# A cross-attention and mixture-of-experts layer on one core: first scores by chunk, queries ahead of heads in slot four, and routing in three segments instead of two

## The chip, the cores and the metric

The kernel runs on one core of a Trainium2 chip. The metric is the device time of one execution in microseconds (us). A core has five engines with queues of their own, which run in order and wait for each other by semaphores: TensorE (PE, matrix products), VectorE (DVE), ScalarE (ACT), GpSimd (POOL) and SyncE (SP, which here only issues DMAs). Matrix products land in PSUM, which has eight banks; everything else lies in SBUF.

## The reference

The input `x` and the context `ctx` are both (8, 256, 256): 8 batches of 256 tokens of width 256.

```python
x = x + xattn(layernorm(x), ctx, ctx, Wq, bq, Wk, bk, Wv, bv, Wo, bo)     # 16 heads of 16
x = x + moe(layernorm(x), ...)
# xattn: Qf, Kf = fft(Q), fft(K);  scores = abs(Qf @ Kf^T) / 4;  softmax(scores) @ V;  @ Wo.T + bo
# moe: logits = h @ router_w.T + router_bias; the 2 best of 16 experts, softmax of the two logits as weights
#      out = sum_k w_k * (silu(h @ gate_k) * (h @ up_k)) @ down_k   +   shared expert of hidden width 256
```

## The kernel before

All arithmetic is float32. **Attention.** The two 8-row halves of each head are folded so that a head's score is one product of queries with masked keys (`k_head`, made by POOL from `k_t` with `head_mask`). A batch has 8 *slots* `i` (unit `u = i // 2` of four heads, tile `i % 2`). Slots are pipelined over batches: in slot `(b, i)` PE makes the transposed scores of batch `b` and the untransposed scores of batch `b + 1`, three double banks (`SCORE_SLOTS`) going round. The untransposed ones only serve to find each row's maximum (`take_max` on DVE, L958; `turn_max`, then SP spreads it through DRAM, `spread_max`, into `all_max`). The transposed ones go through `take_abs` (ACT, L1116), `less_max` (DVE L947, or POOL L889 in slots 1, 3 and 5), and `take_exp` (ACT, L1125), and then PE multiplies them with the values: uses `o0` to `o3` (L1258). DVE transposes these back (L1021), and `normalise_heads` divides (L974, L976) and turns them to `o_t`.

**Small work between the slots.** `PLAN` lists, for each slot, what PE does after the scores: `p_x` (transposes of the normalised input, L1219), `p_k0/1`, `p_q0/1`, `p_v0/1` (projections, L1225), `o0..o3`, `f_out0/1` (output projection), `f_h` (transposes of the second layer norm), `f_router` (logits). All of these share two PSUM banks in turn, in the order of the plan: each use waits until the use two places ahead of it has been read (`misc_read`). `PROLOGUE` holds the first uses of batch 0. The loop starts with `b = -1`, in which only scores of batch 0 are made.

**First layer norm.** `stats_1(n)` on DVE (L934, L939) and `layernorm_1(n)` on POOL (`coefficients`, L848 to L854: four tiny instructions) work on groups of batches, `LN1_GROUPS`; ACT applies them (`normalise_1`, L1135).

**Last batch and routing.** Batch 7 has lists of its own: `LAST_BATCH`, then `CHAIN` (with the shared expert's uses `g0..g3` and `d0`, `d1` of four blocks), and `DVE_CHAIN` and `ACT_CHAIN` for what the other engines do. Routing works in `SEGMENTS`: batches 0 to 4, and batches 5 to 7. For a segment, `largest` and `choose` find the two experts of each token, the use `rank` counts on PE, and `place` writes each token's rows in `sorted_rows` to `pos`. POOL then scatters each of the 16 tiles of 128 tokens twice by an indirect DMA (`sort`, L543): first for its best expert, then, after the row number in it was changed (L556) and the first have landed, for its second (`first`, `second`). Between them POOL computes the second layer norms' coefficients of batches 6 and 7 (`layernorm_2`). `visits` turns the counts into 47 blocks of 128 rows.

**Experts.** When all scatters have landed, SP reads the 47 blocks (L526), and PE, ACT and DVE work through them (`pe_experts`, L694 to L726). At the end the rows are gathered and combined.

## Time and profile before

| | |
|---|---|
| time, median of 3 runs | 364.64 us (364.57 to 365.34) |
| the profiled execution's own time | 363.71 us |
| its span | 361.9 us |
| mean granted clock of PE | 0.964 of full |
| PE busy | 315.1 us (87%) |
| DVE busy | 250.2 us (69%) |
| ACT busy | 214.3 us (59%) |
| POOL busy | 194.0 us (54%) |

The span is what the trace covers; 1.8 us of the execution's own time lie outside it. Rows of the trace have the start in us from the span's start, the busy time in us, the engine, the line of the kernel, the operation, output <- inputs, sizes and count, and in square brackets the idle time before it on its engine with what ended it. A float32 matmul leaves two records: x8 are four matmuls. PE at 87% does not mean that PE sets the time everywhere: the end of each stretch has to be read from its waits.

### The profile page before, as it was taken

To read this page: it belongs to the slowest core of one execution; us is meant where nothing else is said; L and a number is where in the kernel's file an instruction comes from. 1 tells how busy PE (TensorE), PEld (TensorE's weight loads), DVE (VectorE), ACT (ScalarE), POOL (GpSimd) and SP (SyncE) were. 2 spreads that over 40 slices of the span, in tenths; PEclk is the share of its full clock that TensorE was granted. 3 is DMA by queue.
4 is the path that set the end of the run, shared out by engine and by line. 5 is a ranking of instruction groups with operands and counts; after the bars stand their busy time and mean duration, and the time that the engine had idled before them with its cause. 6 is when DMAs were issued, how large, how long until landed. Compare 5 with 4: busy or idle time off the path is not lost.

```text
span 361.9 us, 6981 instructions
## 1 busy us (share of the span) xinstructions
PE 315.1 (87%) x2241; PEld 211.0 (58%) x2241; DVE 250.2 (69%) x553; ACT 214.3 (59%) x378; POOL 194.0 (54%) x201
## 2 busy tenths in 40 slices
PE   3789989998999999998888599898899999999840
PEld 2445555655656655655455345654688888887430
DVE  1498889999997988988899776462243434344197
ACT  2426888898797888886776864211255555554300
POOL 3543757366566483566354787757055656566300
PEclk9899999999999999999898699999999999999995
DMA  6803653641745327209332122257444545441296
GB/s 192 268 1 134 199 165 132 196 155 34 232 147 168 106 111 234 117 32 321 117 119 76 74 92 77 95 202 246 118 145 147 166 141 158 141 143 58 69 382 246
DMA packets 37314, 53.87 MB, mean 149 GB/s; under 512 B 7450, under 2 KB 30109, under 8 KB 35232
## 3 DMA queue, kind: packets, MB, share of 16 engines
q1 hardware_dynamic: 33488, 44.77, 37.7%
q0 software_dynamic: 3792, 8.66, 6.9%
q8 instruction: 19, 0.31, 0.4%
q14 instruction: 15, 0.12, 0.1%
HBM read 40.16 MB, written 15.21 MB: 153 GB/s over the span
## 4 chain that ended last, share of the span: by engine, by line
PE 55%; DVE 19%; ACT 11%; issue 7%; POOL 4%; DMA 2%; SPq 1%; DVEq 0%; POOLq 0%; ACTq 0%
PE ps L1225 15%; PE ps L705 11%; PE ps L1343 6%; PE ps L726 6%; PE ps L1258 5%; DVE neg_max L958 4%; ACT z L1116 4%; PE ps L1370 4%; POOL sorted_rows L543 3%; PE ps L694 3%; ACT z L1125 2%; DVE o_norm L976 2%; DVE z L947 2%; DVE w_gu L641 2%; DVE x L610 2%
## 5 line engine op out<-in xcount | busy, mean ns | idle before, releaser
L958 DVE TENSOR_REDUCE neg_max<-ps 128x4 f32<-128x1024 f32 x64 | 77.2, 1212 | 12.7 <-PE ps L1358 4.0
L889 POOL TENSOR_TENSOR z<-z,all_max 128x1024 f32<-128x1024 f32 x22 | 54.8, 2490 | 55.1 <-ACT z L1116 55.0
L1116 ACT ACTIVATE z<-ps 128x1024 f32<-128x1024 f32 x60 | 61.3, 1021 | 22.1 <-PE ps L1343 20.7
L1343 PE MATMUL ps<-q_t,k_head 32*128 32x256 f32 x448 | 64.4, 405 | 6.5 <-ACT z L1116 4.4
L1125 ACT ACTIVATE z<-z 128x1024 f32<-128x1024 f32 x60 | 63.2, 1054 | 7.7 <-DVE z L947 5.0
L583 POOL DMA_INDIRECT y_dram<-xn,ids x47 | 46.2, 984 | 39.9 <-issue 28.9
L1370 PE MATMUL ps<-k_head,q_t 32*128 32x512 f32 x224 | 64.1, 648 | 0.0
L1343 PEld LDWEIGHTS ps<-q_t,k_head 32*128 32x128 f32 x448 | 38.9, 186 | 27.7 <-ACT z L1116 15.2
L705 PE MATMUL ps<-w_gu,xn_t 128*128 x188 | 48.5, 380 | 0.0
L947 DVE TENSOR_TENSOR z<-z,all_max 128x1024 f32<-128x1024 f32 x38 | 47.1, 1241 | 1.3 <-DMA all_max<-max_dram 0.7
L593 DVE TENSOR_TENSOR k_t<-ps,k_t 128x128 f32<-128x128 f32 x47 | 13.7, 291 | 45.6 <-ACT k_t L660 45.6
L543 POOL DMA_INDIRECT sorted_rows<-h_all,pos x32 | 34.2, 1069 | 13.2 <-issue 7.2
L1258 PE MATMUL ps<-z,v_one 128*32 128x256 f32 x480 | 33.4, 399 | 4.1 <-issue 1.9
L705 PEld LDWEIGHTS ps<-w_gu,xn_t 128*128 128x128 f32 x188 | 32.1, 190 | 2.6
L655 ACT ACTIVATE xn_t<-ps 128x256 f32<-128x256 f32 x47 | 18.0, 383 | 22.8 <-PE ps L694 22.8
L726 PE MATMUL ps<-w_d,hid_t 128*128 x94 | 28.3, 383 | 1.0 <-DVE xn L605 1.0
L1225 PE MATMUL ps<-h_t,sh_gu 128*128 128x512 f32 x64 | 29.1, 597 | 0.0
L660 ACT ACTIVATE k_t<-ps 128x128 f32<-128x128 f32 x47 | 13.0, 277 | 23.3 <-PE ps L705 23.3
L1258 PEld LDWEIGHTS ps<-z,v_one 128*32 128x32 f32 x480 | 13.5, 112 | 20.6 <-issue 9.8
L1225 PE MATMUL ps<-ctx_t,wk 128*128 128x256 f32 x64 | 18.6, 423 | 5.3 <-DMA head_mask<-in_head_mask 5.3
L872 POOL TENSOR_TENSOR k_head<-k_t,head_mask 128x512 f32<-128x512 f32 x16 | 21.2, 1343 | 3.2 <-ACT k_t L1161 3.2
L1225 PE MATMUL ps<-wo,o_t 128*128 128x256 f32 x64 | 18.7, 419 | 2.5 <-DVE o_t L981 2.5
(141 smaller groups left out, 512.3 us busy)
## 6 DMA issues: line engine op xcount, KB each, us to landing
all_max<-max_dram SPq DMA_DIRECT2D x16, 1024.0 KB, 4.8
ctx_t<-sorted_rows SPq DMA_DIRECT2D x47, 136.0 KB, 2.3
w_gu<-y_dram SPq DMA_DIRECT2D x8, 512.0 KB, 6.6
sorted_rows<-clear_tile SPq DMA_DIRECT2D x17, 136.0 KB, 2.2
x<-in_x SPq DMA_DIRECT2D x8, 256.0 KB, 5.9
ctx_t<-in_ctx_t SPq DMA_DIRECT2D x8, 256.0 KB, 5.2
w_gu<-in_gate SPq DMA_DIRECT2D x4, 512.0 KB, 6.4
w_gu<-in_up SPq DMA_DIRECT2D x4, 512.0 KB, 7.7
```

The costliest lines, as they stand in the source:

```text
L583: nc.gpsimd.indirect_dma_start(y_dram, bass.IndirectOffsetOnAxis(ap=ids[:, v:v + 1], axis=0), y_rows[v % RING], None, bounds_check=PAIRS - ...
L705: last = nc.tensor.matmul(ps_gu[v % 2][:, 0:2 * EH], rows_t[:, v % 2, c * P:c * P + P], w_gu[:, bass.ds(e, 1), c, :].rearrange("p o n -> p ...
L726: nc.tensor.matmul(ps_y, hid_t[:, v % 2, :], w_d[:, bass.ds(e, 1), :].rearrange("p o n -> p (o n)"), start=True, stop=True).then_inc(y_ful ...
L889: nc.gpsimd.tensor_tensor(z_tile(b, u, kt), z_tile(b, u, kt), all_max[:, u // 2, u % 2, :], ALU.add).then_inc(less_max_done[1], 1)
L947: nc.vector.tensor_tensor(z_tile(b, u, kt), z_tile(b, u, kt), all_max[:, u // 2, u % 2, :], ALU.add).then_inc(less_max_done[0], 1)
L958: nc.vector.tensor_reduce(neg_max[:, g, 8 * hp:8 * hp + 8].rearrange("p (j t) -> p j t", t=ST)[:, :, t], src.rearrange("p r (m k) -> p (r ...
L1116: nc.scalar.activation(z_tile(b, u, kt), ps_slot[SLOT_AT["t", b, i] % SCORE_SLOTS].rearrange("p r n -> p (r n)"), ACT.Abs).then_inc(abs_do ...
L1125: nc.scalar.activation(z_tile(b, u, kt), z_tile(b, u, kt), ACT.Exp, scale=SCALE).then_inc(probs_done, 1)
L1225: last = nc.tensor.matmul(dst, weights, moving, start=(k == 0), stop=(k == KT - 1))
L1258: last = nc.tensor.matmul(dst[SLOT * j:SLOT * j + SLOT, 0:S], v_one[:, b % 2, kt, head_of(u, j), :], z_tile(b, u, kt)[:, j * S:j * S + S], ...
L1343: last = nc.tensor.matmul(dst[:, r, m * S:m * S + S], k_head[at, b % QK, m, g, kt * P:kt * P + P], q_t[at, b % QK, g, :], start=True, stop ...
L1370: last = nc.tensor.matmul(dst[:, r, :].rearrange("p (m k) -> p m k", m=2), q_t[at, b % QK, g, t * P:t * P + P], k_head[at, b % QK, :, g, : ...
```

## The change

1. **Front.** `PROLOGUE` is reordered so that `p_x` stands between `p_k0` and `p_k1`; ACT normalises batch 0 before it waits for the key weights; POOL masks the keys of batch 0 in two halves (`mask_first_k`), and PE begins the first scores when half 0 of queries and keys is there, with `p_q1` behind them. PE first runs `WARM_UP = 9` matmuls on constants. `load_x(2)` goes ahead of `wv`, and the loads of `x` for batches 4 to 7 behind the output weights.
2. **First layer norm.** Six groups instead of four. Three stay ahead of the loop, three are moved into it, at slots (0, 1), (0, 5) and (1, 5), on DVE and POOL.
3. **Slot four.** `p_q1` stands ahead of `o0`.
4. **Routing.** Three segments: batches 0 to 4, 5 and 6, and 7. `SCATTERS` lists the order of POOL's scatters. `layernorm_2(6)` moves ahead of the eighth scatter. `f_h` and `f_router` of batch 5 move into `LAST_BATCH`; `d0` of block 0 and the second `rank` come earlier in `CHAIN`, and ACT normalises batch 6 first.

```diff
-SEGMENT_BATCHES = (5, 8)
+SEGMENT_BATCHES = (5, 7, 8)
...
+SCATTERS = [("first", 0, 0), ("first", 0, 1), ("second", 0, 0), ("second", 0, 1), ("first", 1, 0), ("first", 1, 1), ("second", 1, 0),
+            ("first", 2, 0), ("first", 2, 1), ("second", 1, 1), ("second", 2, 0), ("second", 2, 1)]
...
-LN1_GROUPS = [range(0, 1), range(1, 2), range(2, 4), range(4, 8)]
+LN1_GROUPS = [range(0, 1), range(1, 2), range(2, 3), range(3, 4), range(4, 6), range(6, 8)]
+LN1_AT = {(0, 1): 3, (0, 5): 4, (1, 5): 5}
...
-    [("o0", 0), ("p_q1", 2)],
+    [("p_q1", 2), ("o0", 0)],
...
-PROLOGUE = [("p_k0", 0), ("p_k1", 0), ("p_x", 0), ("p_q0", 0), ("p_q1", 0)]
+PROLOGUE = [("p_k0", 0), ("p_x", 0), ("p_k1", 0), ("p_q0", 0), ("p_q1", 0)]
+WARM_UP = 9
...
                 for t in HALVES[s][half]:
+                    if t == HALVES[0][1][2]:
+                        layernorm_2(B - 2)
                     sort(t, 0, first_out[s][half])
...
+            number = 1
+            for which, s, half in SCATTERS:
+                if which == "first":
+                    if half == 0:
+                        pool.wait_ge(h_ready, SEGMENT_BATCHES[s])
+                        pool.wait_ge(pos_done, s + 1)
+                    first(s, half)
+                else:
+                    number += 1
+                    second(s, half, number)
...
                     if i == 7 and b >= 1:
                         layernorm_2(b - 1)
+                    if (b, i) in LN1_AT:
+                        layernorm_1(LN1_AT[b, i])
...
             less_max(B - 1, FIRST_ORDER[5])
+            misc_read_of("f_router", B - 3)
             misc_read_of("o0", B - 1)
...
+            normalise_1(0)
             act.wait_ge(k_w_in, 48)
             evacuate("p_k0", 0)
+            evacuate("p_x", 0)
             evacuate("p_k1", 0)
-            normalise_1(0)
-            evacuate("p_x", 0)
...
+                if n == 4:
+                    evacuate("f_h", B - 3)
...
+            pe.wait_ge(set_up, 4)
+            for _ in range(WARM_UP):
+                nc.tensor.matmul(ps[:, 0, :].rearrange("p (a n) -> p a n", a=4), ones_bf[:, :], ones_bf[:, :].unsqueeze(1).to_broadcast([P, 4, P]),
+                                 start=True, stop=True)
             pe.wait_ge(k_w_in, 48)
-            for name, b in PROLOGUE:
+            for name, b in PROLOGUE[:-1]:
...
+                        if i % 4 == 0:
+                            first_queries_keys(i // 4)
                         if i % 2 == 0:
                             first_scores(FIRST_ORDER[i:i + 2])
+                        if i == 0:
+                            shared_use(*PROLOGUE[-1])
```

PE's queue at the program's start, before (`ctx_t,wk` are key projections, `ident,xn` transposes, `xn_t,wq` query projections, `k_head,q_t` scores):

```order
L1225 MATMUL ps<-ctx_t,wk 128x256 x4
L1219 MATMUL ps<-ident,xn 128x128 x4
L1225 MATMUL ps<-xn_t,wq 128x256 x4
L1358 MATMUL ps<-k_head,q_t 128x512 x4
L1219 MATMUL ps<-ident,xn 128x128 x4
```

And in the changed kernel:

```order
L1403 MATMUL ps<-ones_bf 128x512 x9
L1246 MATMUL ps<-ctx_t,wk 128x256 x2
L1240 MATMUL ps<-ident,xn 128x128 x4
L1246 MATMUL ps<-ctx_t,wk 128x256 x2
L1246 MATMUL ps<-xn_t,wq 128x256 x2
L1384 MATMUL ps<-k_head,q_t 128x512 x4
L1246 MATMUL ps<-xn_t,wq 128x256 x2
L1240 MATMUL ps<-ident,xn 128x128 x4
```

The first scores stand two projections sooner, and the second half of the queries stands between them and batch 1's transposes.

POOL's queue around slots 1 to 3 of batch 0, before (`k_head<-k_t` is the mask of batch 2's keys, `z<-z,all_max` is `less_max`):

```order
L881 TENSOR_TENSOR x<-x,bo 128x256 x2
L889 TENSOR_TENSOR z<-z,all_max 128x1024
L872 TENSOR_TENSOR k_head<-k_t,head_mask 128x512 x2
L889 TENSOR_TENSOR z<-z,all_max 128x1024 x2
```

And in the changed kernel:

```order
L896 TENSOR_TENSOR x<-x,bo 128x256 x2
L904 TENSOR_TENSOR z<-z,all_max 128x1024
L856 TENSOR_TENSOR ln_var<-ln_mv,eps_tile 128x2
L858 TENSOR_TENSOR ln_rstd<-ln_var,minus_half 128x2
L860 TENSOR_TENSOR ln_var<-ln_mv,ln_rstd 128x2
L862 TENSOR_TENSOR ln_shift<-zeros,ln_var 128x2
L887 TENSOR_TENSOR k_head<-k_t,head_mask 128x512 x2
L904 TENSOR_TENSOR z<-z,all_max 128x1024 x2
```

The layer norm of batch 3 now stands between the `less_max` of slot 1 and that of slot 3.

PE's queue in the last batch, before, from `f_out1` of batch 6 to `g0` (`misc_read0` and `misc_read1` are the reads of the two shared banks):

```order
L1225 MATMUL ps<-wo,o_t 128x256 [waits o_t_done,misc_read1]
L1225 MATMUL ps<-wo,o_t 128x256
L1258 MATMUL ps<-z,v_one 32x256 [waits misc_read1,probs_done,misc_read0]
L1258 MATMUL ps<-z,v_one 32x256 x7
L1258 MATMUL ps<-z,v_one 32x256 [waits probs_done,misc_read1]
L1258 MATMUL ps<-z,v_one 32x256 x7
L1225 MATMUL ps<-h_t,sh_gu 128x512 [waits misc_read0,misc_read1,abs_done]
```

And in the changed kernel:

```order
L1246 MATMUL ps<-wo,o_t 128x256 [waits o_t_done,misc_read0]
L1246 MATMUL ps<-wo,o_t 128x256
L1246 MATMUL ps<-rw,h_t 128x16 [waits misc_read0,misc_read1]
L1246 MATMUL ps<-rw,h_t 128x16 x3
L1279 MATMUL ps<-z,v_one 32x256 [waits misc_read1,probs_done,misc_read0]
L1279 MATMUL ps<-z,v_one 32x256 x7
L1279 MATMUL ps<-z,v_one 32x256 [waits probs_done,misc_read1]
L1279 MATMUL ps<-z,v_one 32x256 x7
L1246 MATMUL ps<-h_t,sh_gu 128x512 [waits misc_read0,misc_read1,abs_done]
```

`f_router` of batch 5 has moved in between, so that `o1` of batch 7 now takes the bank which `f_router` filled.

## Rows read from the trace of the kernel before

**Rows 1.** Stretches: length, busy by engine, PE's clock, DMA share, GB/s.

```profile
5.00:8.00 3.00, 2.71 (x6) 2.18 (x7) 0.00 (x0) 0.47 (x1) 1.00 (x3) 1.00 0.66 210
11.00:15.00 4.00, 3.26 (x8) 2.53 (x8) 1.78 (x9) 1.07 (x2) 2.89 (x8) 0.58 1.04 372
...
60.00:100.00 40.00, 37.75 (x347) 23.75 (x344) 37.81 (x54) 33.32 (x45) 23.14 (x24) 1.00 0.44 140
```

**Rows 2.** Timeline of PE up to the first slot of batch 0.

```profile
5.29 3.41 PE L1225 MATMUL ps<-ctx_t,wk 128*128 128x256 f32 x8 [5.29 <-DMA head_mask<-in_head_mask]
10.34 0.63 PE L1219 MATMUL ps<-ident,xn 128*128 128x128 f32 x4 [1.64 <-ACT xn L1135]
11.74 3.58 PE L1225 MATMUL ps<-xn_t,wq 128*128 128x256 f32 x8 [0.78 <-ACT xn_t L1156]
15.94 1.14 PE L1358 MATMUL ps<-k_head,q_t 32*128 32x512 f32 x8 [0.61 <-issue]
17.01 0.65 PE L1219 MATMUL ps<-ident,xn 128*128 128x128 f32 x4
17.50 1.98 PE L1225 MATMUL ps<-ctx_t,wk 128*128 128x256 f32 x8
...
24.11 1.14 PE L1358 MATMUL ps<-k_head,q_t 32*128 32x512 f32 x8 [1.64 <-DVE neg_max L958]
...
29.78 0.48 PE L1343 MATMUL ps<-q_t,k_head 32*128 32x256 f32 x2 [0.47 <-ACT v_one L1166]
```

**Rows 3.** Timeline of the other engines in the same stretch.

```profile
5.96 0.19 POOL L854 TENSOR_TENSOR ln_shift<-zeros,ln_var 128x2 f32<-128x2 f32 x1
...
9.11 1.08 ACT L1135 ACTIVATE xn<-x,ln_shift,ln_rstd 128x256 f32<-128x256 f32 x2
...
15.36 0.47 ACT L1164 ACTIVATE q_t<-ps,bq 128x256 f32<-128x256 f32 x1 [1.00 <-PE ps L1225]
...
19.47 2.70 DVE L934 BATCH_NORM_STATS2 ln_tiles<-x 128x6 f32<-128x256 f32 x8
```

**Rows 4.** Timelines of POOL and ACT: batch 0, and one layer norm.

```profile
40.09 2.35 POOL L889 TENSOR_TENSOR z<-z,all_max 128x1024 f32<-128x1024 f32 x1
...
72.64 0.20 POOL L848 TENSOR_TENSOR ln_var<-ln_mv,eps_tile 128x2 f32<-128x2 f32 x1 [3.13 <-DVE ln_mv L999]
...
73.97 0.19 POOL L854 TENSOR_TENSOR ln_shift<-zeros,ln_var 128x2 f32<-128x2 f32 x1
...
42.49 1.05 ACT L1125 ACTIVATE z<-z 128x1024 f32<-128x1024 f32 x1
```

**Rows 5.** Timeline of DVE: the same division beside POOL's work and alone.

```profile
79.87 2.63 DVE L976 TENSOR_TENSOR o_norm<-o_blocks,inv_sum 128x512 f32<-128x512 f32 x1
...
103.81 0.69 DVE L976 TENSOR_TENSOR o_norm<-o_blocks,inv_sum 128x512 f32<-128x512 f32 x1
```

**Rows 6.** Timelines of PE, POOL and ACT around slot four, index three.

```profile
107.90 1.07 PE L1258 MATMUL ps<-z,v_one 128*32 128x256 f32 x16 [0.53 <-issue]
...
109.65 2.35 POOL L889 TENSOR_TENSOR z<-z,all_max 128x1024 f32<-128x1024 f32 x1
...
112.13 1.05 ACT L1125 ACTIVATE z<-z 128x1024 f32<-128x1024 f32 x1
...
87.25 0.66 PE L1219 MATMUL ps<-ident,h_all 128*128 128x128 f32 x4 [0.91 <-DVE o_blocks L1021]
```

**Rows 7.** Timelines of DVE, POOL and PE, last batch to the experts' start.

```profile
211.98 1.19 DVE L947 TENSOR_TENSOR ctx_t<-ctx_t,all_max 128x1024 f32<-128x1024 f32 x1
...
238.02 0.96 POOL L543 DMA_INDIRECT sorted_rows<-h_all,pos  x1 [2.86 <-DVE pos L459]
...
253.30 3.69 PE L1225 MATMUL ps<-sh_d,z 128*128 128x256 f32 x16 [0.95 <-DVE z L1030]
...
257.77 0.41 PE L694 MATMUL ps<-ident,ctx_t 128*128 128x128 f32 x2 [0.77 <-DMA ctx_t<-sorted_rows]
```

**Rows 8.** The chain that ended last, where the scatters end.

```profile
252.30 2.42 DMA sorted_rows<-h_all,pos
```

More of the change, by code:

```diff
@@ L379, in program @@
         visits_made = sem("visits_made")
-        first_out = [[sem(f"first_out{s}{half}") for half in range(2)] for s in range(2)]
+        first_out = [[sem(f"first_out{s}{half}") for half in range(2)] for s in range(len(SEGMENTS))]
         second_out = sem("second_out")
@@ L514, in sp_experts @@
             tiles = {}
-            for s in range(2):
+            for s in range(len(SEGMENTS)):
                 for half in range(2):
@@ L548, in first, with second @@
                 for t in HALVES[s][half]:
+                    if t == HALVES[0][1][2]:
+                        layernorm_2(B - 2)
                     sort(t, 0, first_out[s][half])
-            def second(s, half, between=None):
+            def second(s, half, number):
                 tiles = HALVES[s][half]
@@ L556, in second @@
                 nc.gpsimd.tensor_copy(h_all[:, at, D:D + 1].bitcast(U32), pair_number[:, 1, at].unsqueeze(2)).then_inc(numbered, 1)
-                pool.wait_ge(numbered, 2 + 2 * s + half)
+                pool.wait_ge(numbered, number)
                 for t in tiles:
-                    if t == tiles[-1] and between is not None:
-                        layernorm_2(between)
+                    if t == HALVES[0][0][-1]:
+                        layernorm_2(B - 1)
                     sort(t, 1, second_out)
-            pool.wait_ge(pos_done, 1)
             pool.wait_ge(numbered, 1)
-            pool.wait_ge(h_ready, SEGMENT_BATCHES[0])
-            for half in range(2):
-                first(0, half)
-            layernorm_2(B - 2)
-            second(0, 0, B - 1)
-            second(0, 1)
-            pool.wait_ge(h_ready, B)
-            pool.wait_ge(pos_done, 2)
-            for half in range(2):
-                first(1, half)
-            for half in range(2):
-                second(1, half)
+            number = 1
[8 more added lines that the diff above has]
+                    second(s, half, number)
         def pool_experts(pool):
@@ L799, in _ @@
             load_ctx(1)
+            load_x(2)
             sp.dma_start(wv[:, :, :], split_rows("wv")).then_inc(v_w_in, 16)
[L801 removed]
+            load_ctx(2)
             load_x(3)
[L803 to L805 removed]
             sp.dma_start(wo[:, :, :], split_rows("wo")).then_inc(out_w_in, 16)
@@ L810, in _ @@
             sp.dma_start(rb[:, :], a["rb"].to_broadcast([P, E])).then_inc(out_w_in, 16)
+            for b in range(4, B):
+                load_x(b)
             spread_max(0, 0)
@@ L865, in layernorm_2, with mask_first_k @@
                 coefficients(b, slice(0, ST), ln_mv, ln_var, ln_rstd, ln_shift, ln2_stats, ln2_link, ln2_coeff)
+            def mask_first_k(g):
+                read(pool, f"p_k{g}", 0)
+                for m in range(2):
+                    last = nc.gpsimd.tensor_tensor(k_head[:, 0, m, g], k_t[:, g, :], head_mask[:, m:m + 1].to_broadcast([P, S]), ALU.mult)
+                last.then_inc((first_masked, k_masked)[g], 1)
             def mask_k(b):
@@ L893, in _ @@
             pool.wait_ge(k_w_in, 48)
-            mask_k(0)
+            mask_first_k(0)
             layernorm_1(1)
-            for n in range(2, len(LN1_GROUPS)):
-                layernorm_1(n)
+            mask_first_k(1)
+            layernorm_1(2)
             def number_rows():
@@ L1062, in misc_reads @@
                     misc_read_of(name, at)
-            for n in range(len(LN1_GROUPS) - 1):
+            for n in range(LN1_FIRST):
                 stats_1(n)
```

46 lines of the change are left out of this document (24 added, 22 removed).

## The prediction, made before the changed kernel ran

> **What bounds the kernel now.** I read the table of stretches first. No single engine sets the time: between 60 and 100 us PE is busy 37.75 and DVE 37.81 of 40 us [rows 1], and the three engines around the softmax take turns. So the change has to be read at its own four places.
>
> *The front* [rows 2, 3]. The timeline of PE is a chain without slack. The key projections start at 5.29, when the last of the key constants lands. Only then does ACT evacuate them and normalise batch 0 (9.11; no idle time in brackets, so it waited for nothing but its own queue, while POOL's coefficients were ready at 5.96 + 0.19 = 6.15). Transposes follow at 10.34, both query projections at 11.74, ACT's second evacuation at 15.36, and the first scores at 15.94. After them PE waits once more: 1.64 us ahead of 24.11, for DVE, which at 19.47 spends 2.70 us on eight layer-norm statistics for batches 4 to 7. The first slot of batch 0 starts at 29.78, and everything later hangs on it.
>
> *PE's clock in it.* Eight records took 3.41 us at 5.29, 3.58 at 11.74, and 1.98 at 17.50 [rows 2]: the first two ran at 1.2 GHz, the third at 2.4. The clock column has 0.58 for 11 to 15 us but 1.00 for 5 to 8, where the durations say otherwise [rows 1]; I go by the durations.
>
> *Slot four* [rows 6]. In the steady batches PE waits 0.53 us ahead of `o0`, whose last probabilities are just coming.
>
> *The end of routing* [rows 7, 8]. POOL idles 2.86 us until 238.02 because batch 7's choice is late, then issues twelve scatters; the last begins at 252.30 and lands 2.42 us later, and the experts start at 257.77, 0.77 us after PE ran out of other work at 253.30 + 3.69 = 256.99. PE is thus almost as late as the scatters.
>
> **The change part by part.**
>
> *Warm-up.* Nine bf16 matmuls of 512 columns have no row. A bound from below is nothing, since PE is idle to 5.29 anyway. From above: a float32 record of 256 columns took 3.41 / 8 = 0.426 us at the low clock [rows 2]; one of 512 columns would take 0.85 us, and nine 7.7 us, which from about 1.1 us would delay the keys by 3.5 us. I take half of that, since bf16 goes through once where a float32 record goes twice (an estimate from eight records for four matmuls): 3.8 us, done at 4.9, under the wait for the constants. Their own cost is then nothing, by 0.4 us of cover.
>
> *First scores.* ACT normalises at 6.15, done 7.3; PE transposes to 8.1 (0.63 us) behind the first projection; then one key and one query projection, then an evacuation (0.47 us) with a hand-over of about 0.14 us on either side. At 1.98 / 2 = 0.99 us each the first scores start at 10.9, at 3.41 / 2 = 1.7 us each at 12.2. But they don't carry the gain alone. The second query projection now stands behind them, and in ACT's queue batch 1's normalisation stands behind its evacuation: scores 1.1, projection with its gap 1.1, evacuation and normalisation 0.47 + 1.08 with hand-overs 1.8, so batch 1's transposes come 4.0 us after the first scores, where before they came 1.07 after (17.01 against 15.94). They start at 14.9, or at 16.1 after a low clock, instead of 17.01. The 1.64 us wait for DVE falls away, since the eight statistics are gone from there. Sum: 2.1 + 1.6 = 3.7 us at the high clock, 0.9 + 1.6 = 2.5 at the low. PE has hardly an idle stretch from the warm-up on in the new order, and after 3.4 us of matmuls before, the four transposes at 10.34 already took 0.63 us, as the ones at 17.01 (0.65). I take **-3.7**.
>
> The Trainium skill, TensorE: Matmul & The Clock Gate, section What's actually happening, has it that the low clock is the default and that activity releases it. Here the trace agrees: 3.41 us against 1.98 for the same eight records. By that rule the term is 3.7, and 2.5 if the warm-up doesn't work.
>
> *Layer norms in the loop.* Nothing here is free. On POOL, four instructions take from 72.64 to 73.97 + 0.19, 1.52 us [rows 4]. At slot (0, 1) they stand ahead of a mask and of `less_max` of slot 3, which ended at 40.09 + 2.35 = 42.44, while its exponential started at 42.49: cover 0.05 us. Behind that exponential in ACT's queue are an evacuation and the next absolute value, then PE. So about **+1.4**; bounds 0 (if POOL's mask runs faster beside a different DVE instruction) and 1.5. On DVE, the same statistics cost 2.70 us for eight plus their aggregation. At slots (0, 1) and (0, 5) DVE has idle time near by; at (1, 5) four of them, 1.35 us and 0.3 for the aggregates, fall where DVE is full [rows 1]. What hides them: 10 us later DVE's division lasts 2.63 us where alone it lasts 0.69 [rows 5], so 1.9 us of it is waiting beside POOL's `less_max`, which ends at its own time; a DVE that comes 1.6 us later waits less. Bounds 0 and 1.65, taken **+0.1**, since the waiting is longer than the delay.
>
> The Trainium skill, SBUF — State Buffer, section SBUF: two separate sides, says that a DVE instruction with two SBUF inputs and a POOL instruction take a common port as a lock, and the later one waits for all of the other. The pair 2.63 and 0.69 us agrees. By it the late statistics cost 0.1; without it, 1.65.
>
> *Slot four.* `p_q1` (1.07 us) fills the 0.53 us wait, so PE is through slot 3 by 0.5 us sooner. But POOL's `less_max` of slot 3 ended at 109.65 + 2.35 = 112.00 and the exponential behind it began at 112.13 [rows 6]: with POOL where it is, only 0.13 us per batch is kept. Five batches: 0.5. The turn of banks also changes: `f_h` now takes the bank that ACT frees, not the one that DVE frees late, worth up to 0.91 us once, at 87.25, of which `p_v0` behind it gives back a part; 0.3. Together **-0.8**; bounds 0 and 5 x 0.53 + 0.91 = 3.6.
>
> *Routing.* Without the 2.86 us of idle time (0.30 of it is each issue's own) and with two more number updates of 0.17 us, the last scatter would begin 2.86 - 0.30 - 0.34 = 2.2 us sooner. PE doesn't follow so far. It is free 0.77 us ahead of the experts; the rest must come out of its idle time, and there `d0` moves into a hole of 0.8 us near 226 and `f_h`, `f_router` of batch 5 into holes near 204. Against it stands a new wait. `o1` of batch 7 takes the bank of `f_router` of batch 5, and DVE reads that only behind the `less_max` at 211.98 + 1.19 = 213.17 [rows 7]; PE used to be past `o0` at 211.7, and now idles 0.8 us, with `g0`, `g2`, `o2` and `o3` queued behind and the last output projection waiting for them. I take 0.77 + 0.3 = **-1.1**; bounds 0 and -2.2.
>
> **Sum.** -3.7 + 1.4 + 0.1 - 0.8 - 1.1 = -4.1. Against the profiled execution's 363.71 (span 361.9 and 1.8 outside) that is 359.6. The median of the runs is 0.93 above that execution, and I apply the same difference to it: 364.64 - 4.1 = **360.5 us**. About 0.2%, 0.7 us, is what a measurement of this kernel can tell from no change.
>
> **The rivals.**
>
> 1. *As summed*, 360.5, with a range of its own from 358.9 to 362.3. Chance 0.42.
> 2. *The end of routing does not move.* PE's queue is what starts the experts, and the new wait at `o1` eats the holes: 364.64 - 3.0 = 361.6. For it: 0.77 us is all the slack there is today. Against: PE's `d0` hole. Chance 0.15.
> 3. *More is kept.* POOL comes sooner too, so slot four gives 5 x 0.5 = 2.5 instead of 0.8, and the mask is short, which leaves 0.6 of the 1.4 us, and routing keeps 1.5: 364.64 - 3.7 + 0.6 + 0.1 - 2.5 - 1.5 = 357.6. Against it: 112.00 beside 112.13. Chance 0.13.
> 4. *The loop takes the front back.* Low clock in the front (-2.5), POOL's 1.5 and DVE's 1.65 in full: +0.7. With slot four at 0 and routing at -0.7 nothing is left, 364.6; with 0.8 and 1.1 for them it is 363.4. For it: DVE full from 60 us on. Chance 0.20, half of it within 0.2%.
> 5. *Slower.* PE's idle time around `o1` lets its clock fall for the shared expert's products behind it. In the front, four matmuls at the low clock cost 3.41 - 1.98 = 1.4 us more; the units `g0` and `g2` with `o2`, `o3` are as much work twice over, so about 2.9 us on the path, plus 1.2 us for the wait and its queue. It decides only where less than 4.1 us remains: with the front taken back as in 4 (+0.7), slot four at 0.8 and the scatters' full 2.2 us kept, 364.64 + 0.7 - 0.8 - 2.2 + 4.1 = 366.4. Chance 0.10.
>
> **How the numbers follow.** Faster by over 0.2% (below 363.9): 0.42 + 0.15 + 0.13 and half of 4, 0.80. Within 0.2%: 0.10. Slower: 0.10. The range 357.5 to 364.7 leaves out rival 5 and the far ends of the bounds in slot four.
>
> **What the changed kernel's profile would show.** The first key record at about 0.25 us each instead of 0.43, first scores at 10.9, batch 1's transposes at 14.9 and batch 0's first slot at 26.1 (front right). POOL's `less_max` of slot (0, 3) ending, counted from that first slot, 1.4 us later than the 12.7 us of now. PE's wait ahead of `o0` in slot four gone, and batches 3 to 5 shorter by about 0.1 us. No idle time on POOL ahead of batch 5's scatters, a wait of PE for DVE ahead of `o1` of batch 7, and the experts' start 1.1 us sooner relative to the last batch. The experts' stage and the end keep their length. Wrong would make it, above all: a slow warm-up that ends after 5.3 us, more than 2 us of new waits between 30 and 90 us, or another stretch at the low clock in the last batch, where PE idles often.

## The result, and the profile of the changed kernel

| | before | changed |
|---|---|---|
| time, median of 4 runs each | 364.88 us (364.57 to 365.34) | 359.72 us (357.99 to 362.56) |
| profiled execution, its span | 363.71, 361.9 us | 357.99, 355.3 us |
| mean granted clock of PE | 0.964 | 0.989 |

The ratio is 0.9845, with a 95% interval from 0.9801 to 0.9889: 5.2 us less by the medians, where 4.1 were forecast. Ratios and intervals here leave disturbed runs out; medians and ranges are of all runs. Two things stand out before any part is read. The runs of the changed kernel reach over 4.6 us, those of before over 0.8; but four runs say little of a spread, and the seventeen of before in experiment 1 reach over 6.8. And the profiled execution is the fastest of its four.

The front first. The timeline of PE in the changed kernel, up to the first slot of batch 0 (the rows that answer to [rows 2]):

```profile
1.12 4.02 PE L1403 MATMUL ps<-ones_bf 128*128 128x512 bf16 x9 [1.12 <-POOL ones_bf L845]
5.43 1.32 PE L1246 MATMUL ps<-ctx_t,wk 128*128 128x256 f32 x4 [0.28 <-DMA head_mask<-in_head_mask]
...
10.41 1.14 PE L1384 MATMUL ps<-k_head,q_t 32*128 32x512 f32 x8 [0.62 <-ACT q_t L1183]
...
14.24 0.63 PE L1240 MATMUL ps<-ident,xn 128*128 128x128 f32 x4 [1.63 <-ACT xn L1154]
...
25.28 0.48 PE L1369 MATMUL ps<-q_t,k_head 32*128 32x256 f32 x2 [0.47 <-ACT v_one L1185]
```

The warm-up is through at 5.14, under the wait for the constants. The first scores start at 10.41 (forecast 10.9), batch 1's transposes at 14.24 (14.9), the first slot at 25.28 instead of 29.78 (26.1). The wait for DVE ahead of the third batch's scores is gone.

In the loop, timelines of POOL, ACT, DVE and PE in batches 0 and 1 (against [rows 4] and [rows 5]):

```profile
32.53 0.20 POOL L856 TENSOR_TENSOR ln_var<-ln_mv,eps_tile 128x2 f32<-128x2 f32 x1
32.81 1.56 POOL L858 TENSOR_TENSOR ln_rstd<-ln_var,minus_half 128x2 f32<-128x2 f32 x1
...
36.87 2.35 POOL L904 TENSOR_TENSOR z<-z,all_max 128x1024 f32<-128x1024 f32 x1
...
39.26 1.06 ACT L1144 ACTIVATE z<-z 128x1024 f32<-128x1024 f32 x1 [1.40 <-POOL z L904]
...
65.22 1.39 DVE L952 BATCH_NORM_STATS2 ln_tiles<-x 128x6 f32<-128x256 f32 x4
...
69.66 1.07 PE L1279 MATMUL ps<-z,v_one 128*32 128x256 f32 x16 [1.28 <-DVE x L1007]
```

POOL's layer norm stands ahead of `less_max` of slot 3, and ACT's exponential waits 1.40 us for that. `less_max` ends at 39.22, that is 13.9 us behind the first slot, where it was 12.7 (1.3 later; 1.4 by the forecast). The second wait was not foreseen: in batch 1 DVE makes four statistics in 1.39 us, its next addition of `x` out of a PSUM bank comes that much later, and PE waits 1.28 us for the bank.

Slot four, timelines of POOL, ACT and PE in batch 3 (against [rows 6]):

```profile
106.92 2.35 POOL L904 TENSOR_TENSOR z<-z,all_max 128x1024 f32<-128x1024 f32 x1
...
109.30 1.06 ACT L1144 ACTIVATE z<-z 128x1024 f32<-128x1024 f32 x1 [0.41 <-POOL z L904]
...
105.62 1.07 PE L1279 MATMUL ps<-z,v_one 128*32 128x256 f32 x16
...
110.90 1.07 PE L1279 MATMUL ps<-z,v_one 128*32 128x256 f32 x16 [0.60 <-ACT h_t L1188]
```

PE no longer waits ahead of `o0` (105.62). It waits 0.60 us ahead of `o1`, and ACT now stands idle 0.41 us for POOL: what PE won there, POOL keeps.

The last batch and the end of routing, timelines of PE and POOL (against [rows 7]):

```profile
207.67 1.07 PE L1279 MATMUL ps<-z,v_one 128*32 128x256 f32 x16 [0.74 <-DVE logits L1024]
...
247.85 3.69 PE L1246 MATMUL ps<-sh_d,z 128*128 128x256 f32 x16 [0.95 <-DVE z L1048]
251.38 0.38 PE L702 MATMUL ps<-ident,ctx_t 128*128 128x128 f32 x2
...
230.89 0.96 POOL L550 DMA_INDIRECT sorted_rows<-h_all,pos  x1 [0.31 <-issue]
...
245.54 0.98 POOL L550 DMA_INDIRECT sorted_rows<-h_all,pos  x1 [0.28 <-POOL h_all L565]
```

POOL's 2.86 us of idle time ahead of its last twelve scatters [rows 7] are gone, and the new wait of `o1` for DVE is there, 0.74 us long. The last scatter begins at 245.54 where it was 252.30 [rows 8]. PE's last shared products end at 247.85 + 3.69 = 251.54; the experts' first transposes already start at 251.38 without a wait for a DMA. PE is now the later of the two.

To find where the time went, the trace is cut at four points: the first slot; the start of ACT's evacuation of the transposes of `xn` for batches 2 and 7 (short: x2, x7; x3 and x4 are the same points of batches 3 and 4); and the experts' first evacuation. The first slot to x2 takes 2.17 us in both and is left out.

| us | first slot | x2 to x3 | x3 to x4 | x2 to x7 | x7 to experts | experts to end |
|---|---|---|---|---|---|---|
| before | 29.78 | 22.08 | 22.59 | 116.94 | 109.32 | 103.6 |
| changed | 25.28 | 23.18 | 23.51 | 118.55 | 105.80 | 103.5 |
| difference | -4.50 | +1.10 | +0.92 | +1.61 | -3.52 | -0.1 |

The sum is -6.5, the difference of the spans. It is more than the medians' 5.2, and the last batches hold the surplus: before, PE's clock is 0.72 from 170 to 176 us, and again below one up to 210; in the changed kernel's profile it is 1.00 over the same stretch, up to 347 us.

### The profile page after: what moved, and what is told of

It reads as the page before. It is cut to its first block, busy times and chain, and to the rows that moved or that the text cites. A ratio compares the mean times of both kernels' runs of the same rounds, so it can differ in the third digit from the quotient of the medians.

```text
span 355.3 us, 7029 instructions
## 1 busy us (share of the span) xinstructions
PE 311.0 (88%) x2251; PEld 207.4 (58%) x2251; DVE 254.3 (72%) x565; ACT 214.3 (60%) x378; POOL 196.2 (55%) x213
## 4 chain that ended last, share of the span: by engine, by line
PE 53%; DVE 20%; POOL 9%; ACT 9%; issue 7%; DMA 1%; DVEq 0%; POOLq 0%; ACTq 0%
PE ps L1246 19%; PE ps L713 11%; PE ps L734 6%; POOL z L904 5%; DVE neg_max L976 4%; PE ps L1279 4%; PE ps L1369 3%; DVE z L965 3%; PE ps L702 3%; ACT z L1144 3%; POOL k_head L887 2%; DVE o_norm L994 2%; PE ps L1396 2%; DVE w_gu L649 2%; ACT z L1135 2%
## 5 line engine op out<-in xcount | busy, mean ns | idle before, releaser
L1369 PE MATMUL ps<-q_t,k_head 32*128 32x256 f32 x448 | 63.4, 400 | 6.6 <-ACT z L1135 4.3
L1396 PE MATMUL ps<-k_head,q_t 32*128 32x512 f32 x224 | 63.1, 640 | 0.0
L965 DVE TENSOR_TENSOR z<-z,all_max 128x1024 f32<-128x1024 f32 x38 | 48.6, 1279 | 0.6 <-DMA all_max<-max_dram 0.6
L550 POOL DMA_INDIRECT sorted_rows<-h_all,pos x32 | 33.0, 1032 | 11.1 <-issue 7.0
L1279 PE MATMUL ps<-z,v_one 128*32 128x256 f32 x480 | 32.1, 385 | 7.7 <-ACT z L1144 3.1
L611 DVE COPY xn<-ps 128x256 f32<-128x256 f32 x47 | 19.5, 415 | 2.0 <-PE ps L734 2.0
L1246 PE MATMUL ps<-wo,o_t 128*128 128x256 f32 x64 | 17.8, 402 | 2.6 <-DVE o_t L999 2.2
L887 POOL TENSOR_TENSOR k_head<-k_t,head_mask 128x512 f32<-128x512 f32 x14 | 18.1, 1315 | 2.4 <-ACT k_t L1180 2.4
```

Of the source, the lines that this page charges most:

```text
L965: nc.vector.tensor_tensor(z_tile(b, u, kt), z_tile(b, u, kt), all_max[:, u // 2, u % 2, :], ALU.add).then_inc(less_max_done[0], 1)
L1246: last = nc.tensor.matmul(dst, weights, moving, start=(k == 0), stop=(k == KT - 1))
L1279: last = nc.tensor.matmul(dst[SLOT * j:SLOT * j + SLOT, 0:S], v_one[:, b % 2, kt, head_of(u, j), :], z_tile(b, u, kt)[:, j * S:j * S + S], ...
L1369: last = nc.tensor.matmul(dst[:, r, m * S:m * S + S], k_head[at, b % QK, m, g, kt * P:kt * P + P], q_t[at, b % QK, g, :], start=True, stop ...
L1396: last = nc.tensor.matmul(dst[:, r, :].rearrange("p (m k) -> p m k", m=2), q_t[at, b % QK, g, t * P:t * P + P], k_head[at, b % QK, :, g, : ...
```

## Experiments

Each is an edit of the changed kernel unless it says otherwise. The theory at their start was the prediction's own list; the rival, that most of the gain is the clock's.

**1. The same again.** No edit.

> The changed kernel, nothing edited, five more rounds and another profile. Its profiled execution of 357.99 us was the fastest of its four runs (to 362.56), with TensorE's granted clock at 1.00 in every stretch up to 215 us, where the kernel before has three stretches at the low clock (172 to 175.8, 196 to 199.3, 202.7 to 209.6 us). Theory A (the change moves the work sooner by 4.5 us in the front, 2.8 us of it left in the loop, and some 2 us more at the end of routing; the clock adds up to 2 us in a lucky execution): median 359 to 360.5, the first slot of batch 0 again at 25.3 us, and executions at 360 or over show low-clock stretches between 160 and 215 us. Theory B (most of the 5.2 us is clock): executions spread to 363 and the median is within 1.5 us of the kernel before.

Median of six 361.27 us (358.53 to 364.0) against 365.51 for the kernel before on that chip; ratio 0.9869 [0.9809, 0.9929]. The first slot is at 25.39, x2 to x7 takes 118.76. From x7 to the experts it takes 107.68 against 105.80; 1.69 of that are in the shared products at the end, where the clock is 0.93 from 215 to 240 us. The parts are the same, but the median lies above theory A's 359 to 360.5, and the runs do reach up to 363 and over, as theory B had it; B's other sign, a median within 1.5 us of the kernel before, is missed by far (4.2). So the gain is real, and the spread is real too: over ten runs of the changed kernel the median is 359.7, the range 358.0 to 364.0.

**2. No warm-up.**

```diff
-WARM_UP = 9
+WARM_UP = 0
```

> Only the nine warm-up products are left out. The rest of the change in the front stays (scores by chunk, batch 1 behind them, statistics elsewhere). Theory A (the prediction's own split of the front: 2.1 + 1.6 us at the high clock, 0.9 + 1.6 at the low): the first key record is back at about 0.43 us a record, the first scores come near 11.6 to 12.2 instead of 10.41 us, the first slot of batch 0 at 26.4 to 26.8 instead of 25.28, and the time is 1.2 us over the changed kernel. Rival: the warm-up is worth nothing because DVE and ACT bound the front behind the first scores: first slot within 0.3 us of 25.28. Second rival: the warm-up is the whole gain of the front, 4 us or more.

Timeline of PE in its front:

```profile
5.85 2.05 PE L1246 MATMUL ps<-ctx_t,wk 128*128 128x256 f32 x4 [5.85 <-DMA head_mask<-in_head_mask]
...
12.23 1.14 PE L1384 MATMUL ps<-k_head,q_t 32*128 32x512 f32 x8 [0.62 <-ACT q_t L1183]
...
27.13 0.48 PE L1369 MATMUL ps<-q_t,k_head 32*128 32x256 f32 x2 [0.50 <-ACT v_one L1185]
```

The first key records take 0.51 us each (2.05 for four), with the warm-up 0.33. The first slot comes 1.7 to 1.9 us later, and 1.69 of it is still there at x7 (148.01 against 146.32, the second profile of the changed kernel). So the warm-up is about 1.7 of the front's 4.5 us, where theory A had 1.2; the rest is the order, with 1.2 to 1.5 us for the statistics that left the front (experiment 4). The constants have no part in it: in that second profile the first keys start at 5.88, here at 5.85. The medians can't show it: 361.03 us of twelve runs (359.62 to 364.22).

The warm-up does not always come in time. Timeline of PE in the front of experiment 5's kernel, which has it:

```profile
5.72 2.08 PE L1246 MATMUL ps<-ctx_t,wk 128*128 128x256 f32 x4 [0.58 <-DMA head_mask<-in_head_mask]
...
26.35 0.48 PE L1369 MATMUL ps<-q_t,k_head 32*128 32x256 f32 x2 [0.47 <-ACT v_one L1185]
```

The four records are as slow as without it (2.05), and the first slot is 1.0 us later than in experiment 1. The profile of experiment 8 is the same (2.07 us, first slot 26.57). In the other nine profiles with a warm-up the four took 1.13 to 1.82 us. So 1.7 us is what the warm-up gives where it works. The prediction's case of one that doesn't work, 1.2 us dearer, came up in two profiles of eleven, at 1.0 and 1.2 us.

**3. Slot four back.**

```diff
-    [("p_q1", 2), ("o0", 0)],
+    [("o0", 0), ("p_q1", 2)],
```

> One line of the plan: in slot four the head product o0 again stands ahead of the query projection p_q1, all else as changed. Theory A (POOL's less_max of slot 3 bounds the exponential that PE would gain on; only 0.13 us a batch and 0.3 once are kept): 0.8 us over the changed kernel, PE waits about 0.5 us ahead of o0 again in five batches, and batches 3 to 5 are longer by about 0.1 us each. Rival 1 (PE's 0.53 us are kept in full): 2.5 to 3.6 us over. Rival 2 (the wait only moves, to o1 behind f_h): no difference beyond 0.3 us; the profile after speaks for it, since PE there waits 0.6 us ahead of o1 for ACT's h_t in three batches.

Timeline of PE in batch 3:

```profile
106.15 1.07 PE L1279 MATMUL ps<-z,v_one 128*32 128x256 f32 x16 [0.54 <-issue]
...
111.97 1.07 PE L1279 MATMUL ps<-z,v_one 128*32 128x256 f32 x16
```

The wait ahead of `o0` is back, and that ahead of `o1` (111.97) is gone: in this batch the wait mostly moves, as rival 2 said. From batch 0 on the batches take 0.13, 0.24, 0.26, 0.09 and 0.07 us more than in the second profile of the changed kernel: 0.79 us, where 0.8 were forecast. The 0.09 is what POOL leaves of 0.54. Rival 1, the full 2.5 us, falls. The median, 363.56 us (359.16 to 364.88), is 2.3 over that of experiment 1, which is more than any part of the trace ahead of x7 gives; experiments 5, 9 and 10 show a cause that can do this.

**4. Layer norms back in the front.**

```diff
-LN1_GROUPS = [range(0, 1), range(1, 2), range(2, 3), range(3, 4), range(4, 6), range(6, 8)]
-LN1_AT = {(0, 1): 3, (0, 5): 4, (1, 5): 5}
+LN1_GROUPS = [range(0, 1), range(1, 2), range(2, 4), range(4, 8)]
+LN1_AT = {(-1, 1): 3}
```

> The layer norms of batches 2 to 7 go back to the front (statistics of batches 2 and 3 and of 4 to 7 as before), none is left in the loop; warm-up, scores by chunk, slot four and routing stay as changed. Theory A (by the prediction: the eight statistics ahead of DVE's softmax cost 1.6 us in the front, and their removal from the loop gives back the 1.1 to 1.4 us on POOL at slot (0, 1)): first slot of batch 0 at 26.5 to 27 instead of 25.28, the sixth slot's transposes of batch 0 again 18.9 us behind the first slot instead of 20.0, and the end within 0.5 us of the changed kernel, either side. Rival: the statistics are worth more in the loop than in the front, and the kernel is 1 us or more faster than the changed one. Second rival: the front gain is lost for good, 1.5 us or more slower.

Timeline of DVE and PE:

```profile
16.54 2.70 DVE L952 BATCH_NORM_STATS2 ln_tiles<-x 128x6 f32<-128x256 f32 x8
...
31.52 1.23 DVE L965 TENSOR_TENSOR z<-z,all_max 128x1024 f32<-128x1024 f32 x1 [2.27 <-DMA all_max<-max_dram]
...
21.17 1.14 PE L1384 MATMUL ps<-k_head,q_t 32*128 32x512 f32 x8 [1.12 <-DVE neg_max L976]
```

The first slot is 1.45 us later (26.84 against 25.39), and DVE's first `less_max` waits 2.27 us for the maxima, which left late too. Of the 1.45 us, 0.25 are there already at the first scores (10.77 against 10.52), behind key records that took 1.82 us instead of 1.13. Batch 1 is 1.15 us shorter (22.36 against 23.51), batch 0 only 0.38 (22.99 against 23.37). At x7 the two kernels are level, 146.23 and 146.32, and so are the medians, 360.87 and 361.27 us. Moving the layer norms as a whole is worth nothing that can be measured; it carries 1.2 to 1.5 us from the front into the loop.

**5. Batch 3's layer norm behind POOL's `less_max` of slot 3.**

```diff
-LN1_AT = {(0, 1): 3, (0, 5): 4, (1, 5): 5}
+LN1_AT = {(0, 3): 3, (0, 5): 4, (1, 5): 5}
```

> One entry of a table: the layer norm of batch 3 stands at slot (0, 3) of the loop instead of (0, 1), so that POOL's four instructions (1.5 us) come behind its less_max of slot 3 and not ahead of it. Theory A (of the 4.5 us won at the first slot 1.1 are lost in batch 0, and POOL's queue ahead of less_max of slot 3 is where): the sixth slot's transposes of batch 0 come about 19 us behind its first slot instead of 20.0, and 0.5 to 1.1 us of it is left at the end. Rival 1: the 1.5 us only move to POOL's next less_max, of slot 5, and nothing is gained. Rival 2: DVE's statistics, not POOL, are what costs there: no change at slot six, and later a wait of DVE's own.

x2 to x3 takes 22.21 us against 23.37. But the median is 361.13 us (358.75 to 361.74), no better. The gain was there at x7 and gone at the experts: x7 to the experts took 109.56 us, against 105.80, with a clock of 1.00 up to the place where it went. Timelines of POOL, DVE and PE in batch 6 of this kernel:

```profile
176.73 2.34 POOL L904 TENSOR_TENSOR z<-z,all_max 128x1024 f32<-128x1024 f32 x1 [2.30 <-ACT z L1135]
...
176.76 3.40 DVE L965 TENSOR_TENSOR z<-z,all_max 128x1024 f32<-128x1024 f32 x1
...
181.92 1.13 PE L1246 MATMUL ps<-wv,ctx_t 128*128 128x256 f32 x4 [3.21 <-DVE o_blocks L1039]
```

And the same place in the changed kernel's first profile:

```profile
176.65 3.44 POOL L904 TENSOR_TENSOR z<-z,all_max 128x1024 f32<-128x1024 f32 x1 [2.30 <-ACT z L1135]
...
176.67 1.21 DVE L965 TENSOR_TENSOR z<-z,all_max 128x1024 f32<-128x1024 f32 x1
...
179.64 1.13 PE L1246 MATMUL ps<-wv,ctx_t 128*128 128x256 f32 x4 [1.02 <-DVE o_blocks L1039]
```

The two `less_max`, POOL's of slot 3 and DVE's of slot 2, become ready within 0.03 us of each other. One runs in its own time, the other for both, and the program leaves open which one. The recorded starts don't tell it either: POOL's stands ahead in both profiles, by 0.03 us where POOL won and by 0.02 where DVE did. Here this is called the toss. POOL's is wanted later than DVE's, so when DVE loses, ACT's exponential and PE wait: PE's wait is 3.21 instead of 1.02 us, and by the transposed `h` of batch 5, in the last batch, 3.78 us are lost (61.15 against 57.37 us from x7, of which a part may be the clock's, at its low level from 183.4 us on). The Trainium skill, SBUF — State Buffer, section SBUF: two separate sides, calls the pair of ports that DVE and POOL share "an exclusive lock", which the one that starts first holds for its whole instruction. That one waits for all of the other agrees: 3.40 beside 2.34 and 3.44 beside 1.21 us. That the first to start holds it can't be seen here, since POOL's recorded start is the earlier one in both.

**6. Router read early.**

```diff
-            less_max(B - 1, FIRST_ORDER[5])
             misc_read_of("f_router", B - 3)
+            less_max(B - 1, FIRST_ORDER[5])
```

> In the last batch DVE reads the router's result of batch 5 one less_max sooner, so that PE's o1 of batch 7 finds its bank free. Theory A (the wait of 0.74 us ahead of 207.67 is on the path to the last output projection): the wait is gone, everything behind it in the last batch comes 0.5 to 0.8 us sooner, and so do the last scatter and the end. Rival 1: the wait only moves, because PE then waits for the probabilities or for the shared expert's inputs: below 0.3 us. Rival 2: DVE's read now waits for PE's f_router itself and holds the less_max of slot 5 back: slower by up to 1 us.

The median is 358.63 us (358.19 to 361.97), ratio 0.9827 [0.9779, 0.9876]. The wait ahead of `o1` is gone, and no other took its place. Its size, 0.69 us where 0.5 to 0.8 were expected, is read in experiment 11, beside a kernel with nearly the same low stretch of the clock. In this profile POOL's `less_max` in batch 6 came 0.82 us behind DVE's, and DVE won; five of its six spans lie between 356.2 and 357.6, the sixth is 360.0.

**7. Edits 5 and 6 together.**

> The later layer norm of batch 3 and the earlier router read together. Theory A: the two are at different places and add, 1 to 1.9 us under the changed kernel, or 357.8 to 358.7 us. Rival: batches 1 to 5 are bound by POOL and DVE and swallow the first, routing the second: no difference beyond 0.5 us.

Median 357.88 us (356.88 to 363.73), ratio 0.9791 [0.9744, 0.9837], within the 357.8 to 358.7 that were expected. x2 to x3 takes 21.92 us, against 23.37. The profiled execution is the slowest one, 363.73: DVE lost the toss in it, and PE's clock was low for 17.2 us between 179 and 235.

**8. Routing back.** Two segments, the old orders of the last batch and of the chain, `layernorm_2(6)` in its old place:

```diff
-SEGMENT_BATCHES = (5, 7, 8)
+SEGMENT_BATCHES = (5, 8)
...
-CHAIN = [("g1", 0), ("f_h", 6), ("f_out0", 7), ("f_out1", 7), ("g3", 0), ("f_router", 6), ("d0", 0), ("f_h", 7), ("rank", 1), ("f_router", 7),
+CHAIN = [("g1", 0), ("f_h", 5), ("f_out0", 7), ("f_out1", 7), ("g3", 0), ("f_router", 5), ("f_h", 6), ("f_router", 6), ("f_h", 7), ("d0", 0),
```

> The end of routing is put back as before: two segments (batches 0 to 4, and 5 to 7) with the old orders of the last batch and of the chain behind it, and the layer norm of tokens of batch 6 ahead of the second scatters of the first segment. The front, the layer norms in the loop and slot four stay as changed. Theory A (the prediction's 1.1 us for routing, bounds 0 and 2.2; the milestones after show 2.8 us won at the end of batch 5 and 6.6 at the end, of which some is clock): 1.1 to 2.2 us over the changed kernel at the median, POOL idles about 2.9 us ahead of batch 5's scatters again, and the experts start some 45.8 to 46.5 us behind the last batch's first slot, as before, against 43 to 44 in the changed kernel. Rival 1: the new segments are worth nothing and the late gain was all clock: within 0.5 us. Rival 2: they are worth more than the bound, 3 us or over.

Timeline of POOL and PE at the end of routing:

```profile
239.41 0.96 POOL L549 DMA_INDIRECT sorted_rows<-h_all,pos  x1 [2.86 <-DVE pos L465]
...
259.17 0.41 PE L700 MATMUL ps<-ident,ctx_t 128*128 128x128 f32 x2 [0.79 <-DMA ctx_t<-sorted_rows]
```

The 2.86 and the 0.79 us are back as before [rows 7]. DVE lost the toss here, so the fair partner is experiment 3, which lost it too, with a clock of 0.91 and 0.86 over the same stretches (170 to 190, 190 to 215 us) as here. x7 to the experts: 111.85 against 110.35, of which slot four's edit makes 0.08, so routing is worth about 1.6 us (111.85 - 110.27); bounds were 0 and 2.2. The medians, 364.43 and 361.27, differ by more than the 1.1 to 2.2 us expected, and may hold the toss and the clock besides.

**9 and 10. The toss decided, either way.** In batch 6 POOL waits for DVE (`dve_first`), or DVE for POOL (`pool_first`):

```diff
+                if (b, i) == (B - 2, 3):
+                    pool.wait_ge(less_max_done[0], less_max_number(b, 2, 0))
```

```diff
+                if (b, i) == (B - 2, 2):
+                    dve.wait_ge(less_max_done[1], less_max_number(b, 3, 1))
```

> The changed kernel with one wait more: in batch 6 POOL's less_max of slot 3 waits until DVE's of slot 2 is done. The traces so far show a coin toss there. Counted from the arrival of batch 7's xn_t, POOL starts at 30.65 and DVE at 30.67 or 30.68 us, both ready at the same moment; in the changed kernel's first profile DVE's took 1.21 and POOL's 3.44 us, in four others DVE's took 3.4 and POOL's 2.34, and then PE waits 3.21 us for DVE's o_blocks and batch 7 comes some 3.7 us later. Theory A (this toss makes the two groups of times of the changed kernel, 357 to 358 and 360 to 361 us of span): the upper group is gone, nearly all spans lie within 2 us of each other, the median falls to 358.5 to 359.5 us. Rival 1 (the groups are the granted clock's, which is at its low level in 0 to 17 us of a profiled execution between 170 and 234 us): the spread of 5 us stays. Rival 2: the wait itself costs, because POOL's starts at 31.9 instead of 30.65: 1 us slower in all executions.

> The same toss decided the other way: in batch 6 DVE's less_max of slot 2 waits until POOL's of slot 3 is done. Theory A: every execution is one that lost the toss, batch 7 comes 3.7 us later than in the first profile of the changed kernel, and the median is 362 to 363 us, 3 to 4 us over the kernel that gives DVE the first turn. Rival (the clock makes the groups): the same two groups and the same median as the changed kernel, within 1 us.

With DVE first the median is 359.08 us and all six runs lie within 1.03 us, 358.69 to 359.72, although their mean clock goes from 0.966 to 0.983. With POOL first the median of twelve is 363.19 (360.95 to 365.53). Timelines of POOL and DVE in batch 6, DVE first:

```profile
176.89 1.21 DVE L967 TENSOR_TENSOR z<-z,all_max 128x1024 f32<-128x1024 f32 x1
...
178.26 2.35 POOL L906 TENSOR_TENSOR z<-z,all_max 128x1024 f32<-128x1024 f32 x1 [3.71 <-DVE z L967]
```

and POOL first, with PE:

```profile
177.71 2.35 POOL L904 TENSOR_TENSOR z<-z,all_max 128x1024 f32<-128x1024 f32 x1 [2.95 <-ACT z L1137]
...
180.19 1.22 DVE L967 TENSOR_TENSOR z<-z,all_max 128x1024 f32<-128x1024 f32 x1 [3.03 <-POOL z L904]
...
183.18 1.13 PE L1248 MATMUL ps<-wv,ctx_t 128*128 128x256 f32 x4 [3.16 <-DVE o_blocks L1041]
```

Theory A holds in both for the medians: the order of these two instructions is worth 4.1 us. The two traces show 2.95 us of it between x7 and the experts (109.76 against 106.81), of which a part can be the clock's, low for 3.4 us more with POOL first. So the order makes a large part of the changed kernel's spread, but not all: with POOL first twelve runs still reach over 4.6 us, and in experiment 11, with DVE first, six reach over 5.3.

Nor are toss and clock independent. Of the nine profiles that leave the order open, six have the two starts within 0.04 us of each other (the first profile and experiments 3, 4, 5, 7 and 8), and DVE won only in the first. In the other three (experiments 1, 2 and 6) a stretch at the low clock begins at 169.7 to 175.2 us, ahead of the place or across it; POOL came 0.45 to 0.82 us behind DVE, and DVE won. And each of the five lost tosses has a low stretch which begins within 1.5 us of the end of PE's wait of 3.21 us. The clock alone falls as the cause; that the clock decides the toss in part is argued from these profiles, and no run tests it.

**11. Edits 5, 6 and DVE first.**

> The changed kernel with the layer norm of batch 3 at slot (0, 3), the router's result of batch 5 read one less_max sooner, and DVE's turn first in batch 6. Theory A: the 1.5 us that the first gave in the loop, the 0.5 to 0.9 us that the second gave in the last batch, and the settled toss add: 1.5 to 2.4 us under the kernel with DVE's turn first alone, a median of 356.5 to 357.5 us, and no span over 358. Rival: the last batch is fixed by low stretches of the clock, which come wherever PE idles, and half of it is lost: 358 us.

Median 357.85 us (356.49 to 361.77), ratio 0.9804 [0.9743, 0.9865]. Against DVE first alone: x2 to x3 21.93 against 23.37, so 1.44 us for the layer norm, and 0.69 us between the transposed `h` of batch 5 and that of batch 7 (21.48 against 22.17, clock low over nearly the same stretch in both) for the router read. Five spans are 354.6 to 356.2, the sixth is 359.0 at the lowest mean clock, 0.962. Two of its expectations are missed, and the rival's 358 us is the nearer: the median is 1.2 us under DVE first alone, not 1.5 to 2.4, and one span is over 358. What made the slow one is open, as it has no trace. It is the best version here beside experiment 7's, from which its median can't be told.

**12. The kernel before, with DVE first.** The edit of 9, in the kernel before.

> The kernel before with the same one wait, and nothing of the change. In its profile POOL's less_max of slot 3 in batch 6 started 0.37 us behind DVE's, beside a stretch at the low clock that ended at 175.4 us, so that execution had not lost the toss; its spans on these chips reach from 361.3 to 368.1 us. Theory A (the kernel before has the same toss): its upper group, 364.5 us of span and more, goes away, the median falls by 1 to 1.5 us to about 364, and the change measured between two kernels whose turn is settled is 4.5 to 5.5 us. Rival: the kernel before has no toss there, its spread stays and its median does not move, and part of the change's measured gain was won or lost by the toss alone.

Ratio 1.0013 [0.9976, 1.005]; median 366.19 us (364.27 to 367.99). Nothing moved and the spread stayed: the theory misses here, the rival holds. Stretches of this kernel, columns as in [rows 1]:

```profile
225.00:255.00 30.00, 28.14 (x107) 18.85 (x106) 13.30 (x61) 4.67 (x8) 18.87 (x25) 0.89 0.46 161
```

and of the changed kernel with DVE first:

```profile
225.00:255.00 30.00, 27.26 (x108) 17.18 (x107) 14.01 (x57) 3.96 (x9) 17.75 (x23) 1.00 0.55 188
```

Here it is the clock. At 0.89 among the shared products, the last transposed `h` to the experts took 32.20 us, in the profile of before, with a clock of 1.00 there, 28.84. In four more of its executions the mean clock was the same 0.955, and these five are its longest spans, 365.3 to 366.1 (the others 362.4 to 364.7). Between the kernels with DVE first, on one chip, the change is worth 7.1 us by the medians and 5.7 by the fastest spans.

## Why the prediction was right, and where it was not

The time was forecast as 360.5, measured as 359.7, in the range and on the right side. Its likeliest case, as summed, is what happened; but its terms were not all of the right size. That their sum comes within 0.3 us is in part luck: the front and routing were 1.3 us better than forecast, the late statistics 1.05 us worse.

| step | forecast | measured | by |
|---|---|---|---|
| front | -3.7 | -4.5 | first slot 25.28 for 29.78 |
| POOL's layer norm at (0, 1) | +1.4 | +1.4 | experiments 11 and 9 (1.2 by experiments 5 and 1) |
| DVE's late statistics | +0.1 | +1.15 | experiment 4, batch 1 |
| slot four | -0.8 | -0.8 | experiment 3 |
| routing | -1.1 | -1.6 | experiments 8 and 3 |
| sum | -4.1 | -4.4 | |

*The front* came 0.8 us better: 0.5 at the first scores, 0.7 at batch 1's transposes, 0.8 at the first slot. At the first scores about 0.35 of it is that the next projection started at 7.74, where the prediction had PE busy with the transposes to 8.1; the rest is the hand-overs around an evacuation, 0.62 us in all where 0.47 + 2 x 0.14 were allowed. The sum took the high clock from the first scores on, and that held.

*The late statistics* are the step that failed. The prediction held that "a DVE that comes 1.6 us later waits less", since the division 10 us later waits for POOL anyway. The division did lose only 0.28 us of its waiting (2.35 for 2.63 us [rows 5]). Ahead of it, and not looked at, DVE frees a bank for PE: `x<-ps,x`, which stands behind the statistics. PE waited 1.28 us there. The term stood near the far end of its bounds, 1.65. The rule on the shared ports that was weighed there fits the division, but the delay reached PE by another way.

*Slot four* was right in its size and its reason, POOL's `less_max` of slot 3. The 0.3 us given to the bank of `f_h` was not measured by itself; PE's wait there is as long as it was, 0.89 us at 84.51 for ACT, where it was 0.91 for DVE.

*Routing.* Idle time gone, the scatters no longer last, the wait of `o1` for DVE 0.74 us for 0.8 forecast, PE the bound at the end: all as said, 0.5 us better. The 0.69 us of experiment 11 show that this wait lay on the path.

*What no step named* is the toss in batch 6. It costs the changed kernel up to 4.1 us by the medians of experiments 9 and 10, and the first profile had won it. The prediction's rivals all worked with mechanisms of fixed size; nothing in it said that the time would come in two groups. Some 2.1 us remain between the sum of the parts, 4.4, and the spans' 6.5. They lie in the last batches, where PE's clock was low in three stretches before and in none in the changed kernel's first profile; no run separated them from the rest. What such a stretch costs depends on the place: 3.4 us of low clock cost 1.69 us among the shared products (experiment 1), but 6.8 us of it from 199.0 on only 0.8 (22.17 us from the transposed `h` of batch 5 to that of batch 7 with DVE first, 21.40 in the first profile). The stretches of before lie as the latter does and have 13.6 us in all, which at that rate is 1.5 us, an estimate.

*Left open.* Whether the kernel before ever comes near the toss: in both its profiles PE's clock was low from 172 or 173 us on, just ahead of the place, and in the one that leaves the order open DVE was 0.4 us ahead of POOL. And of the 2.3 us between the medians of experiments 1 and 3, how much is a different share of lost tosses.

## What to carry to other kernels

Before you say that a delay on one engine is swallowed by its next wait, look at what that engine frees in between: a bank that it reads out may release another engine long before the wait comes. Where two engines' large instructions on SBUF become ready at nearly the same time, ask which of them is wanted first and fix the order by a semaphore; here one wait gave the better order every time and took 4.1 us off the worse one. It does not settle the spread for good: six runs lay within 1 us with it, and six of the kernel of experiment 11, which has it too, within 5.3. And compare kernels stage by stage between points of their traces: parts of 0.1 to 1.5 us were read in one profile each, where six runs of one kernel that reach over 5 us hide them. Look at the clock of both stretches first.

## What the runs showed of the hardware

With both ready within 0.04 us of each other, either DVE's instruction took 2.2 us longer or POOL's 1.1: DVE's alone 1.21 us, behind POOL's 3.40; POOL's alone 2.34, behind DVE's 3.44. In both orders the second one ends at the same moment, 3.4 us after the start. DVE won one of six such ties.

Nine warm-up products, 3.7 to 4.0 us of them, raised PE's clock in time for the first four key records in most profiles and not in all: the four took 1.13 us in six, 1.32 to 1.82 in three, and 2.07 and 2.08 in two, which is the 2.05 of no warm-up.

PE's clock fell in all eleven further profiles of the changed kernel and its edits, at places between 169 and 234 us that differ from profile to profile, and never in the full batches before. (One more, at the program's end, is in every profile, and lowers the mean clocks.) Most of these places have waits of PE of 1 to 3.2 us near by; the stretches from 227.7 and 230.8 us on, in experiments 1 and 7, lie among the shared products. A low stretch costs little in the batches: 3.4 us of it from 169.7 on cost 0.2 us (57.59 against 57.37 us from x7 to the transposed `h` of batch 5), 6.8 us from 199.0 on 0.8. It costs 1.7 us (experiment 1, 3.4 us long) and 3.4 us (experiment 12, 6.9 us long) where it falls on the shared products; in the first of these PE is busy for all 5.00 us from 227 to 232. It can even help: in experiments 1, 2 and 6 one stood ahead of the toss, and POOL came after DVE.
